# Window attention and outlook attention on one core: the first layer's logits in 64x64 TensorE tiles, two heads at a time

## The diff under test

The four-head and two-head matmuls of a window are replaced by three matmuls of one shape, each for two heads: 64 rows, 49 stationary columns (the queries of a window) and 2 x 49 moving columns (block-diagonal keys). Heads 0 and 1 lie on partitions 0 to 63 and write bank 0, heads 2 and 3 on partitions 64 to 127 and write bank 1; heads 4 and 5 lie on partitions 0 to 63 for even pairs of windows and 64 to 127 for odd ones. The two windows of a pair go to the two column halves in turn. The mask of the keys keeps two blocks in place of four, and ScalarE fills heads 4 and 5 in six operations of 196 columns in place of three of 392. The slots of logits, bias and probabilities are renumbered accordingly. Since rows 49 to 63 and 113 to 127 of the banks are no longer written, both banks are zeroed once at the start. The diff, cut to its core:

```diff
-        kmask = sb("kmask", [128, QH])
+        kmask_in = sb("kmask_in", [128, QH])
+        kmask = sb("kmask", [128, 2])
         ident = sb("ident", [128, 128])
         rel_sb = sb("rel_sb", [128, HEADS, NTOK])
         mask_sb = sb("mask_sb", [128, 2, PAIRS, NTOK])
-        bias = sb("bias", [128, 2, PAIRS, HEADS, NTOK])
+        bias = sb("bias", [128, 2, SLOTS, NTOK])
         xn = sb("xn", [CH + 1, 2, NC, NWIN, PADW])
-        q = sb("q", [128, 2, NWIN, PADW])
-        kbd = sb("kbd", [128, 2, QH, ROW])
-        q_rest = sb("q_rest", [64, 2, NWIN, PADW])
-        kbd_rest = sb("kbd_rest", [64, 2, RH, ROW])
+        q = sb("q", [128, 2, ROW])
+        kbd = sb("kbd", [128, 2, 2, ROW])
+        q_rest = sb("q_rest", [128, 2, ROW // 2])
+        kbd_rest = sb("kbd_rest", [128, 2, 2, ROW // 2])
         vbd = sb("vbd", [128, 2, NWIN, 3, 2 * HD])
-        logit = sb("logit", [128, PAIRS, HEADS, NTOK])
-        prob = sb("prob", [128, 2, PAIRS, HEADS, PADW])
+        logit = sb("logit", [128, SLOTS, NTOK])
+        prob = sb("prob", [128, 2, SLOTS, PADW])
...
+        def slots_of(p, hp):
+
+            bank, place = (hp, p % 2) if hp < 2 else (p % 2, 2)
+            first = 2 * (6 * (p // 2) + 3 * bank + place)
+            return slice(first, first + 2)
...
-        def windows(s2):
-            return s2.rearrange("p (w n) -> p w n", n=NTOK)
+        def pairs(s2):
+            return s2.rearrange("p (a n) -> p a n", n=2 * NTOK)
+
+        def of_parity(s2, odd):
+            return s2.rearrange("p (a b n) -> p a b n", b=2, n=2 * NTOK)[:, :, odd, :]
 
         def act_q(act, r, s):
 
             past(act, s_raw, 2 * (r - 1))
             act.wait_ge(qk_raw, 3 * r + 1)
-            act.activation(q[:, s, :, 0:NTOK], windows(QK[0][:, 0:ROW]), ACT.Copy, scale=QSCALE) \
-                .then_inc(q_ready, 1)
+            act.activation(q[:, s, :], QK[0][:, 0:ROW], ACT.Copy, scale=QSCALE).then_inc(q_ready, 1)
             act.wait_ge(qk_raw, 3 * r + 3)
-            act.activation(q_rest[:, s, :, 0:NTOK], windows(QK[0][0:64, 0:ROW]), ACT.Copy, scale=QSCALE) \
-                .then_inc(rest_ready, 1)
-            for h in range(RH):
-                act.activation(kbd_rest[HD * h:HD * (h + 1), s, h, :],
-                               QK[0][64 + HD * h:64 + HD * (h + 1), 0:ROW], ACT.Copy).then_inc(rest_ready, 1)
+            for odd in range(2):
+                act.activation(pairs(q_rest[64 * odd:64 * odd + 64, s, :]), of_parity(QK[0][0:64, 0:ROW], odd),
+                               ACT.Copy, scale=QSCALE).then_inc(rest_ready, 1)
+                for h in range(2):
+                    act.activation(pairs(kbd_rest[64 * odd + HD * h:64 * odd + HD * (h + 1), s, h, :]),
+                                   of_parity(QK[0][64 + HD * h:64 + HD * (h + 1), 0:ROW], odd),
+                                   ACT.Copy).then_inc(rest_ready, 1)
 
         def dve_k(dve, r, s):
 
             past(dve, s_raw, 2 * (r - 1))
             dve.wait_ge(qk_raw, 3 * r + 2)
-            dve.tensor_tensor(kbd[:, s, :, :], QK[1][:, 0:ROW].unsqueeze(1).broadcast_to([128, QH, ROW]),
-                              kmask[:, :].unsqueeze(2).broadcast_to([128, QH, ROW]), ALU.mult) \
+            dve.tensor_tensor(kbd[:, s, :, :], QK[1][:, 0:ROW].unsqueeze(1).broadcast_to([128, 2, ROW]),
+                              kmask[:, :].unsqueeze(2).broadcast_to([128, 2, ROW]), ALU.mult) \
                 .then_inc(k_ready, 1)
 
...
         def pe_logits(pe, r, s, half):
 
             pe.wait_ge(k_ready, r + 1)
-            pe.wait_ge(rest_ready, (1 + RH) * (r + 1))
+            pe.wait_ge(rest_ready, RESTS * (r + 1))
             at(pe, s_biased, 2 * r + half)
-            for p in range(2):
-                for w in range(2):
-                    win = 4 * half + 2 * p + w
-                    rows, keys = slice(64 * w, 64 * w + 64), slice(win * NTOK, (win + 1) * NTOK)
-                    pe.matmul(SB[p][rows, 0:QH * NTOK], q[:, s, win, :], kbd[:, s, :, keys],
-                              start=True, stop=True)
-                    mm = pe.matmul(SB[p][rows, QH * NTOK:HEADS * NTOK], q_rest[:, s, win, :],
-                                   kbd_rest[:, s, :, keys], start=True, stop=True)
+            pe.sem_inc(logits_begun, 1)
+            for place in range(3):
+                for bank in range(2):
+                    for w in range(2):
+                        rows = slice(64 * bank, 64 * bank + 64)
+                        if place < 2:
+                            first = (4 * half + 2 * place + w) * NTOK
+                            queries, keys = q[rows, s, first:first + NTOK], kbd[rows, s, :, first:first + NTOK]
+                        else:
+                            first = (2 * half + w) * NTOK
+                            queries = q_rest[rows, s, first:first + NTOK]
+                            keys = kbd_rest[rows, s, :, first:first + NTOK]
+                        mm = pe.matmul(SB[bank][64 * w:64 * w + NTOK, 2 * place * NTOK:2 * (place + 1) * NTOK],
+                                       queries, keys, start=True, stop=True)
             mm.then_inc(s_raw, 1)
 
         def dve_bias(dve, r, half, last_row):
 
             past(dve, s_raw, 2 * r + half + 1)
             at(dve, exp_ready, r)
-            for p in range(2):
+            for bank in range(2):
+                slots = slice(HEADS * (2 * half + bank), HEADS * (2 * half + bank + 1))
                 add = dve.tensor_tensor(
-                    logit[:, 2 * half + p, :, :].rearrange("p h m -> p (h m)"),
-                    SB[p][:, 0:HEADS * NTOK],
-                    bias[:, last_row, 2 * half + p, :, :].rearrange("p h m -> p (h m)"), ALU.add)
+                    logit[:, slots, :].rearrange("p h m -> p (h m)"), SB[bank][:, 0:HEADS * NTOK],
+                    bias[:, last_row, slots, :].rearrange("p h m -> p (h m)"), ALU.add)
             add.then_inc(s_biased, 1)
 
...
-                                  prob[:, s, p, 2 * hp:2 * hp + 2, :].rearrange("p h m -> p (h m)"),
+                                  prob[:, s, slots_of(p, hp), :].rearrange("p h m -> p (h m)"),
...
+            for bank in range(2):
+                dve.memset(SB[bank][:, :], 0.0).then_inc(s_zeroed, 1)
...
+            dve.tensor_tensor(kmask[:, :], kmask_in[:, 0:2], kmask_in[:, 2:4], ALU.add).then_inc(bias_ready, 1)
...
+            pe.wait_ge(s_zeroed, 2)
```

More of the change, by code:

```diff
@@ L37 @@
 QH = 128 // HD
-RH = HEADS - QH
+SLOTS = HEADS * PAIRS
 K = 3
@@ L199, in window_layer @@
         v_raw, v_ready = sem("v_raw"), [sem("v_first"), sem("v_second")]
-        s_raw, s_biased = sem("s_raw"), sem("s_biased")
+        logits_begun = sem("logits_begun")
+        s_zeroed, s_raw, s_biased = sem("s_zeroed"), sem("s_raw"), sem("s_biased")
         top_ready, centred = sem("top_ready"), sem("centred")
@@ L208, in window_layer @@
         measured, summed_up = sem("measured"), sem("summed_up")
-        NCONST, ZEROED = 9, 7
+        NCONST, ZEROED = 9, 5
+        RESTS = 6
+        def slots_of(p, hp):
+            bank, place = (hp, p % 2) if hp < 2 else (p % 2, 2)
+            first = 2 * (6 * (p // 2) + 3 * bank + place)
+            return slice(first, first + 2)
         stats = Stats(sb, sem, "l0", OB[0:CH, :], gmat,
@@ L317, in dve_bias @@
             at(dve, exp_ready, r)
-            for p in range(2):
+            for bank in range(2):
+                slots = slice(HEADS * (2 * half + bank), HEADS * (2 * half + bank + 1))
                 add = dve.tensor_tensor(
-                    logit[:, 2 * half + p, :, :].rearrange("p h m -> p (h m)"),
-                    SB[p][:, 0:HEADS * NTOK],
-                    bias[:, last_row, 2 * half + p, :, :].rearrange("p h m -> p (h m)"), ALU.add)
+                    logit[:, slots, :].rearrange("p h m -> p (h m)"), SB[bank][:, 0:HEADS * NTOK],
+                    bias[:, last_row, slots, :].rearrange("p h m -> p (h m)"), ALU.add)
             add.then_inc(s_biased, 1)
         def half_of(s4, half):
-            return s4[:, 2 * half:2 * half + 2, :, 0:NTOK].rearrange("p a h m -> p (a h) m")
+            return s4[:, 2 * HEADS * half:2 * HEADS * (half + 1), 0:NTOK]
         def dve_centre(dve, r, half):
@@ L341, in act_exp @@
             past(act, pt_raw, 4 * (r - 1))
-            act.activation(prob[:, s, :, :, 0:NTOK].rearrange("p a h m -> p (a h) m"),
-                           logit[:, :, :, :].rearrange("p a h m -> p (a h) m"), ACT.Exp) \
+            act.activation(prob[:, s, :, 0:NTOK], logit[:, :, :], ACT.Exp) \
                 .then_inc(exp_ready, 1)
@@ L348, in dve_total @@
             at(dve, prob_ready, r)
-            dve.tensor_reduce(total[:, :], prob[:, s, :, :, 0:NTOK].rearrange("p a h m -> p (a h) m"),
-                              AX.X, ALU.add).then_inc(total_ready, 1)
+            dve.tensor_reduce(total[:, :], prob[:, s, :, 0:NTOK], AX.X, ALU.add).then_inc(total_ready, 1)
             dve.wait_ge(total_ready, r + 1)
@@ L355, in pool_scale @@
```

(16 more changed lines are left out.)

## What the kernel has to compute

```python
qkv = xw @ qkv_weight.T + qkv_bias            # xw: 2048 windows x 49 tokens x 192
q, k, v = ...                                 # each windows x 6 heads x 49 x 32
q = q * head_dim ** (-0.5)
attn = jnp.einsum('whnd,whmd->whnm', q, k)    # the logits
attn = attn + rel_bias[None]
attn = attn + mask
attn = softmax(attn, axis=-1)
out = jnp.einsum('whnm,whmd->whnd', attn, v)
out = out.transpose(0, 2, 1, 3).reshape(B * nW, N, C)
out = out @ proj_weight.T + proj_bias
...
x = x + L0(gn(x))
x = x + L1(gn(x))                             # L1: outlook attention, 3x3, stride 2
```

## Baseline

| | |
|---|---|
| median of 3 runs | 9164.59 us (9161.89 to 9167.89) |
| span of the profiled execution | 9173.7 us |
| first matmul of the second layer's logits (L849) starts at | 5418.4 us |
| TensorE busy | 8934.0 us (97%) |
| VectorE busy | 5889.0 us (64%) |
| ScalarE busy | 4123.9 us (45%) |
| GpSimd busy | 1552.6 us (17%) |
| logits, 128-row matmuls (L308) | 1120.9 us busy, 4096 records, mean 355 ns |
| logits, 64-row matmuls (L310) | 778.7 us busy, 4096 records, mean 269 ns |
| granted TensorE clock from 1000 to 4500 us | 1.00 in every stretch looked at |

### Its profile

One profiled execution on the slowest core, in us unless ns is written; L12 is line 12 of the kernel. 1 busy time (PEld: TensorE's weight loads), 2 busy tenths in 40 slices (PEclk: granted clock), 3 DMA queues, 4 the chain that ended last, 5 costly groups with the idle time before them and its releaser, 6 DMA issues. The chain is left out here.

```text
span 9173.7 us, 193903 instructions
## 1 busy us (share of the span) xinstructions
PE 8934.0 (97%) x74372; PEld 6113.4 (67%) x74372; DVE 5889.0 (64%) x8560; ACT 4123.9 (45%) x8995; POOL 1552.6 (17%) x1297
## 2 busy tenths in 40 slices
PE   7999999999999999999999979999999999999999
PEld 4555555655555555555555557777777777777777
DVE  5665666666666666666666656666676666667665
ACT  3444444444444444444444434444544444455454
POOL 1111111111111111111111112222222222222222
PEclk9999999999999999999999989999999999999999
DMA  1101101001010010110100112222222222222222
GB/s 26 42 21 31 32 21 42 21 21 42 21 42 21 21 42 21 31 32 21 42 21 21 32 41 65 65 65 65 65 61 62 65 65 64 62 62 61 63 62 60
DMA packets 95558, 394.69 MB, mean 43 GB/s; under 512 B 14065, under 2 KB 14961, under 8 KB 88882
## 3 DMA queue, kind: packets, MB, share of 16 engines
q1 hardware_dynamic: 95026, 387.29, 14.9%
HBM read 233.09 MB, written 154.14 MB: 42 GB/s over the span
## 5 line engine op out<-in xcount | busy, mean ns | idle before, releaser
L940 DVE STREAM_TRANSPOSE t<-z 96x2784 f32<-96x2784 f32 x384 | 1168.7, 3062 | 519.8 <-PE l_bank L975 437.2
L357 POOL TENSOR_TENSOR prob<-prob,rtotal 128x1176 f32<-128x1176 f32 x256 | 559.5, 2186 | 4794.5 <-DVE rtotal L352 4794.5
L975 PE MATMUL l_bank<-t,v 96*32 96x87 f32 x21504 | 1321.7, 366 | 16.1 <-DVE t L940 16.1
L951 PE MATMUL l_bank<-wv,xn 96*96 96x96 f32 x14336 | 1271.9, 249 | 29.6 <-ACT v L959 29.6
L951 PEld LDWEIGHTS l_bank<-wv,xn 96*96 96x96 f32 x14336 | 1235.2, 165 | 88.6 <-ACT v L959 45.3
L975 PEld LDWEIGHTS l_bank<-t,v 96*32 96x32 f32 x21504 | 1131.8, 134 | 183.8 <-issue 35.9
L319 DVE TENSOR_TENSOR logit<-l_bank,bias 128x294 f32<-128x294 f32 x1024 | 427.4, 460 | 1258.5 <-PE l_bank L310 1257.9
L308 PE MATMUL l_bank<-kbd,q 128*64 128x196 f32 x4096 | 1120.9, 355 | 24.7 <-DVE kbd L263 23.3
L239 PE MATMUL l_bank<-xn,wqkv 96*128 96x392 f32 (+1 forms) x3072 | 1098.1, 504 | 17.2 <-ACT q L250 13.6
L934 ACT ACTIVATE z<-a 32x252 f32<-32x252 f32 (+1 forms) x2304 | 928.7, 403 | 372.6 <-DVE t L940 189.5
L391 ACT ACTIVATE pt<-l_bank 128x384 f32<-128x384 f32 x1024 | 474.6, 489 | 1060.0 <-PE l_bank L366 1059.7
(11 more groups left out here) (94 smaller groups left out, 10642.0 us busy)
## 6 DMA issues: line engine op xcount, KB each, us to landing
rows<-x_scratch SPq DMA_DIRECT2D x512, 294.0 KB, 3.6
x<-in_x SPq DMA_DIRECT2D x32, 2352.0 KB, 12.9
x_scratch<-x SPq DMA_DIRECT2D x32, 2352.0 KB, 10.6
out<-rows SPq DMA_DIRECT2D x256, 294.0 KB, 3.0
wqkv<-in_w_qkv SPq DMA_DIRECT2D x1, 436.5 KB
wa<-in_w_a SPq DMA_DIRECT2D x1, 364.5 KB, 3.4
mask_sb<-in_mask SPq DMA_DIRECT2D x1, 196.0 KB
rel_sb<-in_rel SPq DMA_DIRECT2D x1, 147.0 KB
```

Source lines behind the costliest of these rows:

```text
L357: pool.tensor_tensor(pr, pr, rtotal[:, :].unsqueeze(2).broadcast_to([128, PAIRS * HEADS, NTOK]), ALU.mult).then_inc(prob_ready, 1)
L940: dve.transpose(t[:, hs % TSLOTS, :], z[:, hs % ZSLOTS, :]).then_inc(t_ready, 1)
L951: mm = pe.matmul(VB[kb % 2][0:CH, k * CH:(k + 1) * CH], xn[:, s, kc, f, 2 * row:2 * row + K, :].rearrange("p r x -> p (r x)"), wv[:, kc, c ...
L975: mm = pe.matmul(OB[kb][32 * h:32 * h + 32, k * TC:(k + 1) * TC], v[:, row, HD * h:HD * (h + 1)], turned[:, :, row], start=True, stop=True)
```

## Measured

Change in run time: -13.0%.

| | before | after |
|---|---|---|
| median | 9166.24 us (4 runs) | 7973.88 us (7967.11 to 7978.84, 4 runs) |
| ratio | | 0.8699, 95% interval 0.8687 to 0.8711 |
| span of the profiled execution | 9173.7 us | 7977.0 us |
| first matmul of the second layer's logits | 5418.4 us | 4195.2 us |
| TensorE busy | 8934.0 us | 7673.9 us |

The kernel is 1192 us faster, outside the range of 8,170 to 8,500 us. In the profiled runs the first layer gives 1223 us and the second takes 27 us more.

A forecast was written before the change was run, and what follows sets the result against it. The prediction took TensorE, without a gap that matters in the first layer, as the bound. Saving 1.9 us a half, 3.8 us a row, 970 us over 256 rows, less 70 us for small waits, gave 8,265 us, range 8,170 to 8,500.

The forecast's parts named there:

- Drains and overlap: First layer's logits on TensorE: about 0.15 us lost at each shape change; alternating column halves let neighbours overlap, 107 ns a record.
- 45 ns a record as a floor: Logits matmuls of half a row: 24 records at 45 ns are 1.08 us, with one drain 1.25 us.
- The rival that 64-row tiles on changing row halves don't overlap: First layer's logits: 24 records at 82 ns save only some 530 us, about 8,640 us; no chance of its own.
- The rival of a drain at every small matmul: First layer's logits: 12 x 0.31 = 3.72 us a half, 0.58 us more, 9,460 us; chance of slower 0.03.
- Small waits: First layer's rows: 70 us taken off the saving, for waits such as key and query copies ending 0.2 us later.
- The softmax chain: After the second logits of a row: it starts when they end, unchanged TensorE work follows, and nothing else should take over.

## Looking back

### Why the prediction was right in its mechanism and wrong in its size

**The main cause.** A half of the logits was eight matmuls with a change of shape between each and the next, and TensorE ran each alone: 0.48 us and 0.31 us. Of these, 0.33 and 0.16 us are the time in which the columns stream, by an estimate of four cycles a column at 2.4 GHz from the long matmuls of the same trace; the other 0.15 us or so is lost with each change of shape and is called the drain here. With one shape, matmuls on different tiles run at the same time. With the shapes only grouped in the kernel before (four 128-row matmuls, then four 64-row ones, no 64x64 tiles for heads 0 to 3), a half fell from 3.14 to 1.31 us and the kernel to 8229.71 us: 936 of the 1192 us. By an estimate from these numbers, six drains fewer are 0.9 us of those 1.83, and two column halves streaming at once are the rest. With the shapes still mixed and only the column halves alternating, nothing moved: 9166.03 us, ratio 1.0001 (0.9991 to 1.0010). The remaining 256 us come from the 64x64 tiles, whose row halves overlap as well: 0.65 us a half in place of 1.31, times 512, less about 59 us of a new wait for ScalarE and 27 us that the second layer lost.

The Trainium skill, TensorEngine Tiling (Array Packing), section Key Properties, says that changing the tiling mode, not just the tile, drains TensorE, and that different tiles can load and multiply in parallel. This case's trace agrees with both: 0.15 us a change and no overlap across it; 27 ns a record on four tiles against the 84 ns that successive records of one tile are apart at their closest.

**Drains and overlap, in the forecast: right.** The prediction read about 0.15 us lost at every change of shape, and twofold overlap from the second layer's 64-wide matmuls (107 ns a record of 243 columns). By the same reading the kernel before with its shapes grouped and its column halves alternating was put at 1.3 us a half and 8225 us; measured were 1.30 us and 8220.28 us.

**The failed step: 45 ns a record as a floor.** The prediction took the attention matmuls' pace, 44 ns a record, for the least that any record costs, and so 24 records and a drain came to 1.25 us a half. Measured were 0.65 us. The difference, 0.60 us times 512 halves, is 307 us, and the forecast missed by 291 (8,265 against 7,973.88). The 44 ns are not a floor of the engine: the attention matmuls run at 44 ns in the new kernel too, side by side with 27 ns for the logits.

The trace of the kernel before shows what the 44 ns are. Of the three attention matmuls of a window the program sends two to one column half and one to the other, so of 24 records 16 go to one tile and 8 to the other. The unrounded starts show just that: one chain of 16 records, 58 ns apart but for a first step of 94, and the other 8 starting in between. By an estimate 16 x 58 ns and a drain of 0.15 us are 1.08 us; the stretch takes 1.06. The 44 ns are the pace of the busier of two unequally loaded tiles, spread over all 24 records. They come close to what 49 columns take to stream (41 ns, half of 82), but the records do not run one by one. No run evened the two halves out, and why records of 49 columns on one tile are 58 ns apart and not 41 is not shown.

What should have been asked is how many tiles there are and how many records each gets. One 64x64 tile gets 6 of the 24 records of a half of the logits. At 84 ns each that is 0.50 us, and with a drain of 0.15 the 0.65 that was measured. The starts bear it out: records start in fours, 6 to 8 ns apart, and each four comes 84 ns after the one before (124 ns for the second), so the four tiles run fully in parallel. With the column half alone alternating, or the row half alone, a half took 0.86 us (8081.29 and 8090.12 us); with three matmuls in a row on one tile 1.27 us (8280.68 us).

**The rival that 64-row tiles on changing row halves don't overlap (8,640 us): refuted** by the row halves alternating alone, which gave the same 0.86 us as the column halves. **The rival of a drain at every small matmul (9,460 us): refuted** by the 0.65 us itself.

**Small waits: 70 us taken off, about 59 measured, and that is partly luck.** The stretch before a row's first logits grew by 0.23 us in the mean, times 256. The prediction had ScalarE's copies end 0.2 us later with 0.3 us to spare, which would have cost nothing, and the 70 us had no working behind them. In fact ScalarE's six copies of 196 columns take 326 ns each where three of 392 took about 500, so halving the size saved only a third, and they end 2.08 us after the first began (1.53 before), 0.55 us later. The softmax chain took over nowhere, as forecast. VectorE's masking fell from 1.77 to 0.95 us, without an effect that a row shows.

**Not foreseen: the second layer took 27 us longer** (3782 us from its first logits to the end against 3755), with no change in its code. It is not spread: most images take 116.4 us as before, and five take 118.8 to 123.5. In one of the slowest, from 5595 to 5718 us, VectorE is idle for 8.8 us before it normalizes the next rows (`xn`), without a cause that the trace names; in the next image, which is not slow, it is idle there for 5.1 us and waits for the load of the rows. TensorE then waits for values that come late (`v`), and its granted clock falls (first a line of the waits: us in total, times, longest; then a line of the timeline; last the stretch from 5655 to 5675 us, where 0.83 is the mean granted clock):

```profile
DVE xn L818 <- issue: 8.8, 1, 8.8
...
5658.03 5.23 PE L975 MATMUL l_bank<-wv,xn 96*96 96x96 f32 x32 [4.97 <-ACT v L983]
...
5655.00:5675.00 20.00, 16.96 (x219) 15.15 (x220) 13.02 (x23) 12.14 (x28) 2.80 (x7) 0.83 0.28 81
```

The clock stood at 0.50 (1.2 GHz) from 5656.1 to 5662.9 us, and so it did three times more between 6362 and 7309 us, each time within or just behind 3 to 5 us in which TensorE started no matmul (a fifth such stretch, at 4719 us, brought no fall). That is 20.5 us in all at half the clock, where the kernel before has none from 5500 to 9100 us. By an estimate the clock so cost at most 10 us, half of 20.5, and TensorE's wait for `v` grew by 16 us (29.6 to 45.9): together about the 27. The three runs of the changed kernel in another order show the same (3773 to 3797 us), the three of the kernel before in another order do not (3756 to 3757 us). Why VectorE is late in those images stays open; it takes back 2% of the gain.

### What to carry to other kernels

Where small matmuls of different tile shapes take turns, read from the timeline how far apart their starts are: if that is the sum of their streams and a fixed rest, the shape changes are the cost, and putting like shapes next to each other may bring most of the gain without a new layout. Then count how many records the busiest tile gets: that number times the distance between two records on one tile, and one drain, was the time of a group here when the tiles were taken strictly in turn (0.65 us for the logits on four tiles, 0.82 and 0.48 us for the two grouped shapes on two, about 1.06 us for the attention matmuls on two unequally loaded ones). A pace that is read off other matmuls is a mean over their tiles. Before it is taken for a floor, look at how their records are spread.

### What the runs showed of the hardware

- A change of shape (128x64 to 64x64 rows by columns and back) costs about 0.15 us and ends all overlap, also when the two matmuls use different column halves. The unrounded starts split it: of 476 ns for a 196-column matmul that streams 327, its second record comes 218 ns after the first in place of 163, and the next shape 258 ns after that.
- Four 64x64 tiles run fully in parallel: records of four tiles start 6 to 8 ns apart, records of one tile 84 ns apart, at 98 moving columns and a granted clock of 1.00. Row halves overlap as well as column halves; with only one of them alternating in the program the mean is 36 ns a record, with both 27. Matmuls on different row halves always wrote different PSUM banks here.
- On a 128x64 tile, records of 49 moving columns started 58 ns apart (attention matmuls, both kernels).
- Records do not start in program order across tiles: with three matmuls in a row on one tile, the next tile's records start among them. The Trainium skill, TensorE: Matmul & The Clock Gate, Part 3, says that matmuls start and end strictly in program order; the trace of that run shows otherwise for the starts, and the measurement decides.
- A ScalarE copy from PSUM with 196 columns takes 326 ns, one with 392 about 500 ns.
